# Layer 0's score stacks laid out by four, own buffers for the first projections, and a new order of steps

## The chip, the cores and the metric

The kernel runs on one core of one Trainium2 chip. A core has TensorE (matmuls, with the weight loads counted apart as PEld), VectorE (DVE), ScalarE (ACT), GpSimd (POOL) and SyncE (SP), and 16 DMA engines that move data between the memory, SBUF (128 partitions) and back. The metric is the device time of one execution in microseconds (us). The kernel before takes 1156.94 us, the median of three runs (1156.36 to 1158.35).

## The reference

Two decoder layers are computed on x (2 batches of 512 tokens, 256 wide) and a context (2 x 1024 tokens), all in float32.

```python
# layer 0: 16 heads of 16
x = layernorm(x + attn(x, x, x, ..., causal=True))
x = layernorm(x + attn(x, ctx, ctx, ..., causal=False))
x = layernorm(x + moe(x))            # 8 experts, 2 per token
# layer 1: 4 heads of 64
x = x + mha(x, x); x = x + swiglu(x)
x = x + mha(x, ctx); x = x + swiglu(x)

# attn of layer 0
Q, K, V = q_in @ wq + bq, k_in @ wk + bk, v_in @ wv + bv
scores = einsum('bqhd,bkhd->bhqk', Q, K) / sqrt(16)
if causal: scores = where(tril, scores, -inf)
a = softmax(scores)
o = einsum('bhqk,bkhd->bqhd', a, V) @ wo + bo
```

## The kernel before

The program is one list of steps, and every engine walks the same list in order and does its own part of each step; semaphores tie the parts together. So the order of the list is the order of the instructions on each engine, SyncE's DMAs among them. For layer 0 (segment A, both attentions, some 440 us) the list comes from a string, ORDER, one letter a step, and from `first_layer`, which keeps a queue of steps for each letter: M is a score maximum (one pair of heads, 128 queries), U a pair of exponential units (two heads, 128 keys), P the products with the values, N the turn of an output with its denominators, L a step of projection, residual and normalisation, X the context's transposes, keys and values, Y the keys, queries and values of batch 1. What comes ahead of segment A (x transposed, the four projections of batch 0, values) is written out by hand in `schedule`.

*Score stacks.* Scores must be near float32 in accuracy, but the fast matmul rounds its operands. So each projection is split: ScalarE writes the rounded value with the bias (`high_part`, L1409), DVE the remainder (`split`, L1016), and the product is three parts, high x high, high x low and low x high, laid one above the other on the partitions and summed by a single matmul. Two heads lie in the two halves of 64 partitions. In each half rows 0 to 47 hold the three parts of 16 rows each; rows 48 and 49 hold the shift (minus the row maximum, in two parts) on the query side and ones on the key side. A maximum uses 48 rows (`score_passes`, L651); a unit uses 50 and so yields the score minus its maximum, ready for the exponential.

*How the stacks are written.* Parts stand in parts_r, two buffers by turns, [128 partitions, 2 parts, 512]. For one projection chunk SyncE issues six DMAs (`stack_parts`, L1795): 3 parts x 2 halves, each from 64 partitions to 16 neighbouring ones of the stack in `arena_r`, 4 head pairs x 2 KB each, 128 KB. ScalarE's high part of chunk i waits until the DMAs of chunk i - 2 have landed. Keys of the cross-attention's batch 1 go through memory (scratch_k) and are loaded from there. The rows of ones are copied by DMA from the value tile, which POOL fills with ones (`ones_rows`, L1864); the shift rows are written by four DMAs a group (`shift_store`, L1845) from shift_r, which ScalarE fills from a transposed maximum.

*TensorE's banks.* Steps that need a double bank (projections, maxima, transposes of x, values) take a_bank 0 and 1 by turns and wait until the step two before has been read out (`take_a`, L565); units, context transposes and shifts take three b_banks by turns.

*Start.* ScalarE issues eight small DMAs of the q and k biases, then turns the q and k weights of the self-attention (reorders their columns) once all four weights have come. POOL makes the constants.

## Time and profile before

| | |
|---|---|
| median of 3 runs | 1156.94 us (1156.36 to 1158.35) |
| the profiled execution | 1149.12 us, span 1147.4 us |
| TensorE busy over the span | 975.0 us, 85% |
| DVE | 662.8 us, 58% |
| ACT | 533.9 us, 47% |
| POOL | 102.7 us, 9% |
| DMA, mean rate | 81 GB/s |
| mean granted TensorE clock | 0.918 of full |

The page shows the span in 40 equal slices, each digit a busy share in tenths. In the first slices TensorE has 4, 7, 7, 9, the granted clock 9, 6, 7, 9, and the DMA engines 7, 9, 7, 6. The profiled execution is 7.8 us shorter than the median of the runs; the timelines and windows below are of that one execution, in us from the span's start. In a timeline a row has the start, the length, the engine, the line, the operation with its tiles (out<-in, partitions x elements), how often, and in brackets how long the engine stood idle before and what ended that. SPq and ACTq are the DMA issues of those engines. A matmul on float32 operands appears as two records.

### The profile page before, as it was taken

Reading aid. Unit: us, or ns where it says so; the run is one execution under the profiler, and the core shown is the slowest. Engines: PE = TensorE matmul, PEld = TensorE weight load, DVE = VectorE, ACT = ScalarE, POOL = GpSimd, SP = SyncE. Lnnn points to the kernel's source line nnn. Section 1 sums busy time; section 2 is a strip of 40 time slices with the busy share of each in tenths; the row PEclk is TensorE's granted clock in tenths of the full one; section 3 lists DMA queues with packets and bytes.
Section 4 is the critical chain, followed back from the end, with each engine's and each line's share of the span. In section 5 each row is a group of like instructions: output and inputs, shape, how many; then the busy total and the mean of one; then the engine's idle time right before and its main releaser. Section 6 shows DMA issues by size and latency. Waiting matters only on the chain. (4 is left out here: it accounts for less than half of the span.)

```text
span 1147.4 us, 15326 instructions
## 1 busy us (share of the span) xinstructions
PE 975.0 (85%) x5709; PEld 629.7 (55%) x5709; DVE 662.8 (58%) x1024; ACT 533.9 (47%) x978; POOL 102.7 (9%) x90
## 2 busy tenths in 40 slices
PE   4779888988898877579999991689989989999898
PEld 2434454433333324349999991345468765554686
DVE  1524577897787722546767673456554358765633
ACT  2134434457667772139787870433433323335421
POOL 2200011002000100230000005300020120000200
PEclk9679899999899995679999996789989999999899
DMA  7976713452031000376666742003000190030001
GB/s 143 177 84 89 119 39 56 59 82 48 20 52 51 30 10 10 120 265 207 220 215 220 234 130 87 5 1 111 1 1 1 26 194 1 1 111 1 1 1 37
DMA packets 73466, 93.47 MB, mean 81 GB/s; under 512 B 18696, under 2 KB 53264, under 8 KB 73136
## 3 DMA queue, kind: packets, MB, share of 16 engines
q1 hardware_dynamic: 71216, 88.29, 31.7%
q0 software_dynamic: 1536, 4.20, 1.2%
q8 instruction: 46, 0.75, 0.3%
q14 instruction: 28, 0.23, 0.1%
q10 hardware_dynamic: 640, 0.00, 0.0%
HBM read 65.86 MB, written 17.30 MB: 72 GB/s over the span
## 5 line engine op out<-in xcount | busy, mean ns | idle before, releaser
L1057 DVE TENSOR_REDUCE negmax<-a_bank 128x2 f32<-128x1024 f32 (+2 forms) x240 | 260.8, 1114 | 65.9 <-PE a_bank L700 23.2
L1466 ACT ACTIVATE probs<-b_bank 128x512 f32<-128x512 f32 (+1 forms) x302 | 163.2, 588 | 143.3 <-PE b_bank L739 65.0
L776 PE MATMUL o_bank<-probs,vx 128*32 128x512 f32 (+2 forms) x636 | 127.6, 601 | 5.1 <-ACT probs L1466 4.5
L751 PE MATMUL b_bank<-arena_r 50*128 50x512 f32 (+3 forms) x384 | 89.1, 461 | 35.4 <-ACT probs L1466 15.7
L751 PEld LDWEIGHTS b_bank<-arena_r 50*128 50x128 f32 x384 | 39.2, 192 | 109.0 <-ACT probs L1466 49.6
L696 PE MATMUL a_bank<-arena_r 48*128 48x512 f32 (+3 forms) x384 | 85.5, 452 | 11.8 <-DVE negmax L1057 7.9
L848 PE MATMUL b_bank<-parts_r,arena_r 128*128 128x256 f32 x720 | 89.2, 283 | 2.1 <-ACT probs L1524 1.4
L860 PE MATMUL a_bank<-arena_r 128*128 128x256 f32 x720 | 89.7, 284 | 0.0
L848 PEld LDWEIGHTS b_bank<-parts_r,arena_r 128*128 128x128 f32 x720 | 87.5, 191 | 2.6 <-ACT probs L1524 1.6
L860 PEld LDWEIGHTS a_bank<-arena_r 128*128 128x128 f32 x720 | 87.2, 192 | 0.0
L1259 DVE TENSOR_TENSOR arena_r<-arena,arena_r 128x2048 fp32r<-128x2048 f32 x30 | 67.6, 2289 | 16.2 <-ACT arena_r L1515 16.2
L776 PE MATMUL o_bank<-rest,vx 128*32 128x512 f32 (+3 forms) x162 | 72.2, 549 | 0.1
L776 PE MATMUL o_bank<-prob_more,vx 128*32 128x512 f32 (+3 forms) x162 | 72.3, 549 | 0.0
L696 PEld LDWEIGHTS a_bank<-arena_r 48*128 48x128 f32 x384 | 38.0, 193 | 55.7 <-DVE negmax L1057 32.7
L1466 ACT ACTIVATE rest<-b_bank 128x512 f32<-128x512 f32 (+1 forms) x73 | 41.0, 562 | 57.9 <-PE b_bank L751 24.2
L708 PE MATMUL a_bank<-arena_r 128*128 128x512 f32 x192 | 58.6, 435 | 6.9 <-DVE arena_r L1012 5.7
L1524 ACT ACTIVATE probs<-b_bank,b_slot 128x256 f32<-128x256 f32 x120 | 51.0, 465 | 24.6 <-issue 21.0
L1266 DVE TENSOR_TENSOR arena_r<-probs,arena_r 128x512 fp32r<-128x512 f32 x60 | 41.5, 692 | 35.0 <-ACT arena_r L1531 35.0
L739 PE MATMUL b_bank<-arena_r 128*128 128x512 f32 x192 | 59.0, 417 | 1.1 <-DMA arena_r<-shift_r 1.1
L1515 ACT ACTIVATE arena_r<-arena 128x2048 fp32r<-128x2048 f32 x30 | 55.9, 1906 | 0.1
L708 PEld LDWEIGHTS a_bank<-arena_r 128*128 128x128 f32 x192 | 35.3, 200 | 34.3 <-DVE negmax L1057 14.9
L921 PE MATMUL b_bank<-arena_r 128*128 128x512 f32 x192 | 50.2, 397 | 3.6 <-DVE arena_r L1313 3.6
(187 smaller groups left out, 1448.5 us busy)
## 6 DMA issues: line engine op xcount, KB each, us to landing
arena<-in_L_xattn_e_w SPq DMA_DIRECT2D x30, 1024.0 KB, 5.4
arena_r<-parts_r SPq DMA_DIRECT2D x96, 128.0 KB, 5.2
arena_r<-scratch_kr SPq DMA_DIRECT2D x24, 256.0 KB, 10.1
scratch_kr<-parts_r SPq DMA_DIRECT2D x8, 512.0 KB, 3.2
sent<-in_ctx SPq DMA_DIRECT2D x15, 256.0 KB, 3.0
oT<-sent SPq DMA_DIRECT2D x15, 256.0 KB, 4.0
arena_r<-scratch_k SPq DMA_DIRECT2D x24, 128.0 KB, 8.2
arena<-in_ctx SPq DMA_DIRECT2D x2, 1024.0 KB, 12.8
```

Of the source, the lines that this page charges most:

```text
L696: mm = pe.matmul(pair[:, e * S:e * S + n], q, k, start=True, stop=not a.causal)
L708: mm = pe.matmul(pair[:, at:at + n], q, k, start=(i == 0), stop=(i == len(ps) - 1))
L739: mm = pe.matmul(bank[:, 0:w], k, q, start=(i == 0), stop=(i == len(ps) - 1))
L751: mm = pe.matmul(banks[e][:, i * w:(i + 1) * w], k, q, start=True, stop=not a.causal, skip_group_check=i > 0)
L776: mm = pe.matmul(o_bank[at:at + w, q0:S], v_head(a, v_tile(a, b, kt), g * a.G + j), p, start=(kt == 0), stop=(kt == a.KT - 1), tile_positi ...
L848: mm = pe.matmul(bank[:, 0:SLOT], w[m][:, c, f * P:(f + 1) * P], slot_x(s % 2, n)[:, c, :], start=(i == 0), stop=(i == 3 * DC - 1))
L860: mm = pe.matmul(pair[:, t * D:(t + 1) * D], slot_hid(s % 2, m)[:, f, t * P:(t + 1) * P], w[n][:, f, :], start=(i == 0), stop=(i == 3 * FC ...
L1057: dve.tensor_reduce(negmax[:, gi % 2, half, qt, j:j + a.per_job], scores, AX.X, ALU.max, negate=True).then_inc(*a_free.next(step))
L1259: dve.tensor_tensor(w(s % 2, 1), w(s % 2), w(s % 2, 0).bitcast(F32), ALU.subtract)\
L1466: act.activation(prob_bufs[n % ring][:, 0:w], b_slot(key)[:, 0:w], ACT.Exp, scale=a.scale)\
L1515: act.activation(w(s % 2, 0), w(s % 2), ACT.Identity).then_inc(*act_done.next((kind, s)))
L1524: act.activation(slot_gelu[:, f, :], b_slot(key)[:, 0:SLOT], ACT.Gelu, bias=b1S[s % 2][:, f:f + 1]).then_inc(*b_free.next(key))
```

## The change

It does five things.

1. The three parts, and the fourth row for the shift or the ones, are interleaved by four: part r of a chunk goes to rows r, r + 4, r + 8, ... of all 128 partitions, and rows 3 and 7 of each half (SHIFT + 4r) carry the shift. A part is then a single DMA from 128 partitions onto 32 of them (three a chunk instead of six), and every score matmul, a maximum's too, uses the whole 64 rows of its half. So for maxima the shift rows of the query stack must be zero and the remaining fourth rows must be finite: DVE and POOL clear the query stacks and set the key stacks to one at the start (one DVE and four POOL memsets of 4096 elements), a DMA of 32 partitions copies ones for the cross-attention's batch 0, and two small DMAs zero the shift rows again ahead of each query chunk of the cross-attention. Shift rows go out by two DMAs a group.
2. The first four projections have buffers of their own: chunks 2 and 3 use `first_parts`, which lies on `probs`; the first exponential waits until these have left.
3. The weights of k and of q have semaphores of their own, k comes first, and ScalarE issues the q biases after the weights are turned. The router, gain and expert bias loads ("small") and the rows have own steps.
4. TensorE starts with nine matmuls on constants (`keep_clock`).
5. ORDER is new and takes in the start: S are the steps of batch 0 that stood in `schedule`, R the loads.

The diff, cut to what bears on this:

```diff
-SCORE_ROWS = 48
+WAYS = 4
+SHIFT = 3
 ORDER = (
-    "MMMMMMMMMMMMMMMXMUMUYMUPMUMUYXYPUMMUPPMUMYXNUXMMMXPUMUMMMXPXUMUYPPMMYYUXNUPUMMUYPMUPMXUPMUMUXMPUMMMU"
+    "RSSSRRSSSXSSSMMMMXMMMMMXMMXMYYUSUYMMMRUYYMMPMUMXUPMUPMMUMPMUXUPMMMUXXUMPMUPMMUNPMUXMUPMYUMMUYYPUMMUN"
...
+    kinds["R"] = [[("load", x)] for x in ("ctx0", "ctx1", "wca0", "bias_ca", "rows", "small")]
+    kinds["S"] += [[("turn_x", 0)]] + [[("split", "sa0", x, 0, c)] for c in range(DC) for x in "kq"]
+    kinds["S"] += [[("turn_x", 1)]] + [[("v", "sa0", 0, t)] for t in range(TB)]
...
+def part_buffer(i):
+    return i if i < 4 else i % 2
+def parts_before(i):
+    return i - 4 if i < 6 else i - 2
...
+            def keep_clock(n):
+                for _ in range(n):
+                    pe.matmul(o_bank[:, :], onesb[:, :], onesb[:, :].unsqueeze(1).to_broadcast([P, S // P, P]),
+                              start=True, stop=True)
...
-                rows = slice(HALF * (h % 2), HALF * (h % 2) + SCORE_ROWS + (2 if with_shift else 0))
+                rows = slice(HALF * (h % 2), HALF * (h % 2) + HALF)
...
+            keep_clock(9)
...
+            dve.memset(arena_r[:, 0:4096].bitcast(F32), 0.0).then_inc(*vec.next("zeros_of_q"))
...
-                if i >= 2:
-                    act.wait_ge(*part_out[i % 2].when(i - 2))
+                if i >= 4:
+                    act.wait_ge(*part_out[part_buffer(i)].when(parts_before(i)))
...
+                if (seg, n) == ("A", 0):
+                    for i in (2, 3):
+                        act.wait_ge(*part_out[i].when(i))
...
+            bias_of("k")
             act.wait_ge(*pool_done.when("minus_half"))
...
+            turn_weights("k")
+            turn_weights("q")
+            bias_of("q")
...
+            pool.memset(arena_r[:, 16384:20480].bitcast(F32), 1.0).then_inc(*pool_done.next("ones_of_k"))
             pool.memset(vx[:, :], 1.0).then_inc(*pool_done.next("ones_of_v"))
...
+            for at, value in ((20480, 1.0), (4096, 0.0), (12288, 1.0)):
+                pool.memset(arena_r[:, at:at + 4096].bitcast(F32), value).then_inc(*pool_done.next("more_ones"))
...
+                if name == "ca0" and which == "q":
+                    n, z = stack_at(a, which, u, c), SHIFT + WAYS * 2
+                    for r in range(2):
+                        to = SHIFT + WAYS * r
+                        sp.dma_start(as_words(n[to:to + HALF + 1:HALF]), as_words(n[z:z + HALF + 1:HALF]))\
+                          .then_inc(*part_out[part_buffer(i)].next(i, 16))
                 for r, part in enumerate(QUERY_PARTS if which == "q" else KEY_PARTS):
-                    for e in range(2):
-                        src = parts_r[HALF * e:HALF * e + HALF, i % 2, part, :].bitcast(F32)
-                        sp.dma_start(stack_rows(a, which, u, c, e, r), src).then_inc(*part_out[i % 2].next(i, 16))
+                    sp.dma_start(as_words(stack_at(a, which, u, c)[r:P:WAYS]), parts_of(i)[:, part, :].bitcast(F32))\
+                      .then_inc(*part_out[part_buffer(i)].next(i, 16))
...
+                    if step[1] == "sa0":
+                        sp.wait_ge(*vec.when("zeros_of_q"))
+                        sp.wait_ge(*pool_done.when("more_ones" if step[3] else "ones_of_k"))
```

SyncE's queue at the start. In these rows `parts_r` and `first_parts` are projections on their way to the stacks in `arena_r`, `in_ctx` is the context, `ca_w` the cross-attention's weights. Before, behind the loads of x and of the self-attention's weights:

```order
L1767 DMA xtok<-in_x 128x4x256
L1868 DMA arena_r<-vx 2x4096 x6
L1807 DMA arena_r<-parts_r 16x4x512 x12
L1767 DMA arena<-in_ctx 128x8x256
L1807 DMA arena_r<-parts_r 16x4x512 x12
L1767 DMA arena<-in_ctx 128x8x256
L1767 DMA wset<-in_L_xattn_ca_wq 128x2x256
L1767 DMA wset<-in_L_xattn_ca_wk 128x2x256
L1767 DMA wset<-in_L_xattn_ca_wv 128x2x256
L1767 DMA wset<-in_L_xattn_ca_wo 128x2x256
```

Now, at the same place:

```order
L1816 DMA xtok<-in_x 128x4x256
L1816 DMA arena<-in_ctx 128x8x256
L1857 DMA arena_r<-parts_r 32x4x512 x6
L1816 DMA arena<-in_ctx 128x8x256
L1816 DMA wset<-in_L_xattn_ca_wq 128x2x256
L1816 DMA wset<-in_L_xattn_ca_wk 128x2x256
L1816 DMA wset<-in_L_xattn_ca_wv 128x2x256
L1816 DMA wset<-in_L_xattn_ca_wo 128x2x256
L1857 DMA arena_r<-first_parts 32x4x512 x6
L1910 DMA arena_r<-shift_r 2x2x512 x2
```

The first context half moves ahead of the first stacks, the second half and the weights between those of chunk 0 and chunk 1; the copies of ones from `vx` are gone.

TensorE at the start. L592 and L614 are the transposes of x, L604 and L626 those of the context, L629 and L657 the projections, L647 and L675 the values, L696 and L726 the first maximum. Before:

```order
L592 MATMUL a_bank<-ident,xtok 128x128 x8
L629 MATMUL a_bank<-xT,oT 128x512 x8
L592 MATMUL a_bank<-ident,xtok 128x128 x8
L647 MATMUL a_bank<-wset,xT 128x256 x8
L696 MATMUL a_bank<-arena_r 128x128 x2
```

Now:

```order
L606 MATMUL o_bank<-onesb 128x512 x9
L614 MATMUL a_bank<-ident,xtok 128x128 x8
L657 MATMUL a_bank<-xT,oT 128x512 x8
L614 MATMUL a_bank<-ident,xtok 128x128 x8
L626 MATMUL b_bank<-ident,arena 128x128 x8
L675 MATMUL a_bank<-wset,xT 128x256 x6
L726 MATMUL a_bank<-arena_r 128x128 x2
```

Nine matmuls on constants come first, a context transpose stands ahead of the values, and one of the four values goes behind the first maximum.

TensorE at the first unit (L751 and L780, its mask L755 and L784), before:

```order
L604 MATMUL b_bank<-ident,arena 128x128 x8
L696 MATMUL a_bank<-arena_r 128x512 x2
L700 MATMUL a_bank<-mask_q,pick 128x128 x4
L751 MATMUL b_bank<-arena_r 128x512 x2
L755 MATMUL b_bank<-mask_k,pick 128x128 x4
L696 MATMUL a_bank<-arena_r 128x128 x2
```

Now:

```order
L626 MATMUL b_bank<-ident,arena 128x128 x8
L726 MATMUL a_bank<-arena_r 128x512 x2
L730 MATMUL a_bank<-mask_q,pick 128x128 x4
L657 MATMUL a_bank<-xT,oT 128x512 x4
L780 MATMUL b_bank<-arena_r 128x512 x2
L784 MATMUL b_bank<-mask_k,pick 128x128 x4
L675 MATMUL a_bank<-wset,xT 128x256 x2
L780 MATMUL b_bank<-arena_r 128x512 x2
```

Before, 16 maxima and one context transpose stand ahead of the first unit; now 12 maxima, all four context transposes and two projections of batch 1.

## Rows read from the trace of the kernel before

**Rows 1.** Windows: length, busy of PE, PEld, DVE, ACT, POOL; PEclk, DMA, GB/s.

```profile
0.00:38.80 38.80, 19.67 (x48) 11.87 (x48) 6.63 (x9) 6.45 (x10) 11.95 (x22) 0.82 0.82 155
38.80:55.10 16.30, 13.02 (x109) 7.81 (x108) 11.95 (x18) 1.78 (x3) 1.34 (x3) 0.69 0.88 176
45.00:62.00 17.00, 15.41 (x86) 8.29 (x86) 8.35 (x14) 4.24 (x8) 2.33 (x4) 0.50 0.71 175
55.10:119.00 63.90, 51.24 (x389) 27.30 (x385) 23.76 (x43) 24.74 (x48) 0.99 (x2) 0.85 0.73 91
75.70:86.00 10.30, 6.74 (x45) 3.91 (x46) 2.54 (x4) 2.77 (x5) 0.00 (x0) 0.51 0.71 98
103.00:119.00 16.00, 11.31 (x87) 5.98 (x81) 5.69 (x12) 6.61 (x13) 0.00 (x0) 0.93 1.08 127
116.70:123.50 6.80, 4.96 (x32) 3.33 (x33) 3.62 (x8) 3.41 (x7) 0.00 (x0) 0.51 1.07 132
119.00:440.00 321.00, 280.81 (x1950) 120.98 (x1952) 223.61 (x335) 193.91 (x368) 22.61 (x14) 0.96 0.27 49
```

**Rows 2.** Timeline of TensorE, the first 39 us: start, length, what, idle before.

```profile
4.80 1.94 PE L592 MATMUL a_bank<-ident,xtok 128*128 128x128 f32 x8 [4.80 <-DMA xtok<-in_x]
10.28 9.27 PE L629 MATMUL a_bank<-xT,oT 128*128 128x512 f32 x16 [3.54 <-ACT oT L1605]
26.16 1.94 PE L592 MATMUL a_bank<-ident,xtok 128*128 128x128 f32 x8 [6.62 <-DVE parts_r L1026]
32.28 6.68 PE L647 MATMUL a_bank<-wset,xT 128*128 128x256 f32 x16 [4.17 <-DVE parts_r L1026]
```

**Rows 3.** Timeline of all engines, 0 to 36 us.

```profile
2.67 3.74 POOL L1645 MEMSET vx<- 128x4368 f32 x1
...
3.43 2.55 ACTq L1597 DMA_DIRECT2D biasT_sa_bq<-in_L_xattn_sa_bq  x4
...
6.78 1.22 DVE L997 COPY xT<-a_bank 128x1024 f32<-128x1024 f32 x1 [6.78 <-PE a_bank L592]
...
7.91 2.22 ACT L1605 ACTIVATE oT<-wset 128x256 f32<-128x256 f32 x4 [0.41 <-DMA wset<-in_L_xattn_sa_wo]
...
15.57 7.73 SPq L1807 DMA_DIRECT2D arena_r<-parts_r  x12
...
24.55 0.69 ACT L1424 ACTIVATE parts_r<-a_bank,biasT_sa_bk 128x512 fp32r<-128x512 f32 x1 [7.82 <-DMA arena_r<-parts_r]
25.27 0.75 DVE L1026 SCALAR_TENSOR_TENSOR parts_r<-a_bank,biasT_sa_bk,parts_r 128x512 fp32r<-128x512 f32 x1 [7.76 <-ACT parts_r L1424]
...
30.75 0.69 ACT L1424 ACTIVATE parts_r<-a_bank,biasT_sa_bq 128x512 fp32r<-128x512 f32 x1 [5.52 <-DMA arena_r<-parts_r]
```

**Rows 4.** DMA issues, 0 to 60 us: KB each, median us to landing.

```profile
biasT_sa_bq<-in_L_xattn_sa_bq ACTq DMA_DIRECT2D x4, 0.2 KB, 4.6
```

**Rows 5.** DMA issues, 150 to 440 us.

```profile
arena_r<-parts_r SPq DMA_DIRECT2D x24, 128.0 KB, 4.5
...
scratch_k<-parts_r SPq DMA_DIRECT2D x2, 512.0 KB, 2.7
```

**Rows 6.** DMA issues, 64 to 80 us.

```profile
b1T<-in_L_xattn_e_b SPq DMA_DIRECT2D x1, 32.0 KB, 10.7
```

**Rows 7.** Timeline of all engines, 60 to 80 us.

```profile
64.67 10.30 SPq L1807 DMA_DIRECT2D arena_r<-parts_r  x6
...
66.68 1.98 PE L629 MATMUL a_bank<-xT,oT 128*128 128x512 f32 x4
...
68.50 1.04 PE L604 MATMUL b_bank<-ident,arena 128*128 128x128 f32 x8
...
79.26 0.80 PE L751 MATMUL b_bank<-arena_r 50*128 50x512 f32 x2 [6.90 <-DMA arena_r<-shift_r]
```

**Rows 8.** Timeline of TensorE, 110 to 121 us.

```profile
118.53 0.69 PE L751 MATMUL b_bank<-arena_r 50*128 50x384 f32 x2 [3.40 <-ACT rest L1466]
```

**Rows 9.** Timeline of TensorE, 400 to 410 us.

```profile
402.80 0.50 PE L751 MATMUL b_bank<-arena_r 50*128 50x512 f32 x2 [0.78 <-ACT probs L1466]
```

More of the change, by code:

```diff
@@ L262, in insert @@
         inserts.setdefault(at, []).extend(steps)
-    start = [("turn_x", 0)]
-    for c in range(DC):
-        start += [("split", "sa0", "k", 0, c), ("split", "sa0", "q", 0, c), ("load", "ctx%d" % c)]
-    start += [("load", "wca0"), ("turn_x", 1)] + [("v", "sa0", 0, t) for t in range(TB)]
     parts = {"A": first_layer()}
@@ L275, in schedule @@
     parts["C"] = segment(["ca1"], {36: [("load", "mlp_ca1")], 56: [("prepare", "ca1")]}, 6)
-    steps = start + parts["A"][2] + [("load", "wca1"), ("route", 1), ("moe",)]
+    steps = parts["A"][2] + [("load", "wca1"), ("route", 1), ("moe",)]
     steps += [("combine", 0), ("stats", "moe", 0), ("centre", "moe", 0), ("combine", 1)]
@@ L621, in project_chunk @@
                 w = wset[ATT_NO[name] % 2][:, "qk".index(which)]
-                src = source(name, which == "k" and a.nk != S, u)
+                src = source(None if name == "sa0" else name, which == "k" and a.nk != S, u)
                 key = ("split", name, which, u, c)
@@ L744, in unit @@
                 once("shift_in" + name, shift_in[GROUP_NO[name, b, g] % 2], (name, b, g))
-                once("ones_in", ones_in, "second" if name == "ca0" and b == 0 else "first")
                 both = [("unit", SEGMENT[name], n + e) for e in range(2)]
@@ L1155, in turned @@
                 dve.wait_ge(*a_full.when(step))
+                if step[1:] == ("sa0", 0):
+                    dve.wait_ge(*load["small"].when("all"))
                 for c in range(DC):
@@ L1593, in mlp, with bias_of, turn_weights @@
                     mlp_high_h(name, hf, FC - 1)
-            with nc.allow_non_contiguous_dma(reason="biases onto the partitions, a few kilobytes"):
-                for dst, src in bias_columns_of("sa"):
-                    act.dma_start(dst, src).then_inc(*load["bias"].next("all", 16))
+            def bias_of(which):
+                with nc.allow_non_contiguous_dma(reason="biases onto the partitions, a few kilobytes"):
+                    for dst, src in bias_columns_of("sa", which):
+                        act.dma_start(dst, src).then_inc(*load["bias_" + which].next("all", 16))
+            def turn_weights(which):
+                act.wait_ge(*load["wsa0_" + which].when("all"))
+                for e in range(2):
+                    to, of = turning("sa0", which, e)
+                    act.activation(to, of, ACT.Identity).then_inc(*act_done.next(("turned", which)))
+            bias_of("k")
             act.wait_ge(*pool_done.when("minus_half"))
@@ L1600, in _ @@
             act.wait_ge(*act_done.now())
-            act.wait_ge(*load["wsa0"].when("all"))
-            for which in "kq":
-                for e in range(2):
-                    to, of = turning("sa0", which, e)
-                    act.activation(to, of, ACT.Identity).then_inc(*act_done.next("turned"))
+            turn_weights("k")
+            turn_weights("q")
+            bias_of("q")
             for step in STEPS:
@@ L1670, in _ @@
             pool.wait_ge(*load["wca0"].when("all"))
-            pool.wait_ge(*act_done.when("turned"))
+            pool.wait_ge(*act_done.when(("turned", "q")))
             for which in "kq":
@@ L1692, in gain_and_bias @@
                 pool.wait_ge(*a_full.when(("turn", name, b)))
+                if (name, b) == ("sa0", 0):
+                    pool.wait_ge(*load["rows"].when("all"))
                 x = xtok[:, b * TB:(b + 1) * TB, :]
@@ L1839, in stack @@
                 for r, part in enumerate(KEY_PARTS):
[L1840 to L1843 removed]
+                    src = scratch_k[part, c * P:(c + 1) * P, t0:t0 + S]
+                    sp.dma_start(as_words(stack_at(a, which, u, c)[r:P:WAYS]), src.rearrange("(d h) t -> d h t", d=2 * a.HD))\
+                      .then_inc(*stack_in[name, b, c].next("all", 16))
             def shift_store(step):
@@ L1923, in _ @@
             loads("x0", [(xtok[:, 0:TB, :], io["x"][0].rearrange("(t p) d -> p t d", p=P))])
-            weights("sa0")
+            for n, x in enumerate("kqvo"):
+                loads("wsa0" + ("_" + x if n < 2 else ""), [(wset[0][:, "qkvo".index(x)],
+                                                            io[L0 + "sa_w" + x].rearrange("(c p) n -> p c n", p=P))])
             loads("bias_rows", [(row[n], io[L0 + n].partition_broadcast(P)) for n in ("sa_bv", "sa_bo")])
             loads("x1", [(xtok[:, TB:NT, :], io["x"][1].rearrange("(t p) d -> p t d", p=P))])
-            sp.wait_ge(*pool_done.when("ones_of_v"))
-            for at in (12288, 16384, 20480):
-                ones_rows("first", at, lambda rows: vx[rows, 0:4096])
             for step in STEPS:
```

114 lines of the change are left out of this document (59 added, 55 removed).

## The prediction

> **What bounds the kernel now.** I read the page's 40 slices first (they send to the first tenth of the span), then windows over the stage that the change touches, then timelines of the holes. Of the 1147.4 us span, layer 0's two attentions take the first 440 or so, and TensorE is the busy engine there. By windows it is busy 19.67 of the first 38.8 us, 13.02 of the next 16.3, 51.24 of 63.9 up to 119 us, and 280.81 of the 321 behind that [rows 1]. So up to 119 us it idles 35.1 us; the 40.2 us of idle behind lie in small pieces, most of them waits like the 0.78 us for ScalarE at 402.80 [rows 9].
>
> The holes of the first 39 us are four: 4.80, 3.54, 6.62 and 4.17 us [rows 2]. The last two have one cause. The first four projections (k and q, chunks 0 and 1) leave through two buffers, so ScalarE's high part of the third waits 7.82 us, and that of the fourth 5.52 us, until stack DMAs have landed [rows 3]; TensorE's order has the transposes of batch 1 and the values behind these projections. The stack DMAs issued from 15.57 us land one split's worth by 24.55, the next by 30.75. In 103 to 119 us, where stack DMAs are nearly all that runs, all DMA engines are busy (1.08) and move only 127 GB/s [rows 1]. A split has 3 parts of 256 KB, 786 thousand bytes, hence 6.2 us of all DMA engines.
>
> Two more holes. At 72.4 TensorE waits 6.90 us for a shift row; its DMA stood in SyncE's queue behind six stack issues that took 10.30 us from 64.67 [rows 7], since the small loads ahead were still being moved: the expert bias alone, 32 KB, took 10.7 us to land [rows 6]. At 115.1 it waits 3.40 us for exponentials that stand in ScalarE's queue behind a high part without a free buffer [rows 8]. And the holes cost a second time: the granted clock is 0.50 in 45 to 62 us, 0.51 in 75.7 to 86 and in 116.7 to 123.5 [rows 1], the 1.2 GHz level, each time behind a stretch in which TensorE stood or worked less. Eight transposes take 1.94 us at that level and 1.04 at the upper one [rows 2, 7].
>
> **The change, part by part.** All sums are against the profiled execution (1149.12 us, span 1147.4); the median of the runs, 1156.94, is 7.8 above it, and the same difference is taken off it.
>
> *The way to the first score matmul.* Before, it follows the values, at 38.96 us (32.28 + 6.68, rows 2). Now, in order: the nine matmuls of keep_clock start when the identity is made, near 2.67, where POOL's next memset begins [rows 3]. No row has their form. Nearest: 16 records of 512 float columns took 9.27 us, of them the first at 0.85 and the rest near 0.43, the two clock levels; I take 9 x 0.43 = 3.9 us for bfloat16 at the low one; ends 1.9 and 7.7. They end at 6.5, past the arrival of x at 4.80. Transposes 1.94, copy 1.22 [rows 3]: projection k0 starts at 9.7 (before: 10.28, when ScalarE had turned all weights, 7.91 to 10.13; now only k's are awaited, about 1.1 us). At the upper clock a projection is 1.98 us [rows 7], high part 0.69, low part 0.75 [rows 3]: k0's parts are ready at 13.2. The high part of q0 has a new wait: the q biases are issued behind the turned q weights, 7.8 to 10.4 (2.55 us, rows 3), and land 4.6 us later [rows 4], at 15.0. Behind that wait stand the high parts of k1 and q1, on which TensorE's banks hang. q0's parts are ready at 16.5, its three DMAs issued by 18.3. The third and fourth splits have buffers of their own and wait for no DMA. Projection q1 follows at 16.5, then transposes of x and of the context (1.04 each at the upper clock) and three values, paced by DVE: the first score matmul is free at 23. Its stack has landed by 18.3 + 4 = 22.3. First term: 38.96 to 23, **-16** (ends -7 and -18; the short end has keep_clock at 7.7 us and the splits at the low clock).
>
> *How long a stack write takes.* Three DMAs from 128 partitions onto 32 that lie four apart replace six from 64 onto 16 neighbouring ones; the bytes are the same. No row shows such a write. Its bounds are the wide DMA from the same tile to memory, 512 KB in 2.7 us, and the old form in a queue with little else, 4.5 us for 128 KB [rows 5]. At 127 GB/s only three issues of some 0.6 us are won; at 512 KB in 2.7 us a split takes 4 us. I take the latter, the row of the same source.
>
> The Trainium skill bears on it (SBUF — State Buffer, section Door 1: The DMA port swizzle): a transfer's rate goes by the ports that its partitions reach, 16 neighbouring ones reach four ports, measured at 104 GB/s; the trace's 127 GB/s roughly agrees. The next but one section ("Can I just issue two DMAs to hit both halves?") holds that only a transfer over all 128 partitions reaches every port, which speaks against the gain: read so, 32 partitions would move at its 189 GB/s, an estimated 4.2 us a split. By either rule the sum stays as it is, since neither delays the first stack beyond a microsecond.
>
> *From there to the first exponential unit.* Before: 38.9 to 55.1, 16 maxima and one context piece, over half of it at the low clock. Now 12 maxima (0.75 us of DVE each, 11.95/16, and some 0.6 of TensorE, rows 1), four context pieces (1.04), two projections (1.98), a value (1.0) and a shift (0.6): 7.2 + 4.2 + 4.0 + 1.0 + 0.6 = 17.0 us of TensorE, with DVE's 9 beneath. The unit starts at 40, 15 us earlier, with 8 us of context pieces, projections and value done ahead and 2.4 of maxima still owed. Of that lead of 5.6 us part goes again to DVE, which must catch up with the maxima: second term **-3** (-5 to 0, if the clock falls again).
>
> *Stalls of 60 to 119 us.* 6.90 + 3.40 are 10.3. Half the stack issues, two shift stores a group for four. The small loads are not gone: they stand further back in SyncE's queue, with a scratch store and a shift store behind them, and can hold that shift as they did the first: **-6** (0 to -10.3). What is late next is DVE's maximum.
>
> *The clock.* 75.7 to 86 and 116.7 to 123.5 had 6.74 and 4.96 us of work [rows 1], half of which is the loss, and the rest of 45 to 62 lost about 2: together 8. I count **-4** (0 to -9).
>
> *At nothing:* score matmuls of 64 rows for 48 or 50 (the columns stay); DVE's memset of 4096 elements before x arrives, under POOL's 3.74 for 4368 [rows 3]; four more POOL memsets of that size, the last ending near 21.6, on which SyncE waits before k1's stack (first needed by maximum 17 and by the first exponential at 40; uncovered, 5 us); the row of ones as one DMA; eight tiny DMAs that set shift rows to zero ahead of the cross-attention's q.
>
> *The new order behind 119 us.* Idle is 40.2 there, and the counts of steps are the same; behind the last maximum stand 20 pairs of units as before, now with six later steps among them. I take 0 (-10 to +15).
>
> Sum: -16 - 3 - 6 - 4 = -29: profiled execution 1120, **median 1128**.
>
> **Rivals.** (a) *The write is no faster:* the engines still need 6.2 us a split. k0 and q0 land near 28, the first maximum comes 11 us earlier instead of 16, and 60 to 119 us stays bound by DMA: -11 - 2 - 1 = -14, **1143**. For it: no row of such a write. Against it: 512 KB from the same source in 2.7 us, so the engines themselves have room. (b) *Given back:* the early work was taken from where it filled waits, and behind 119 us DVE (223.61 of 321 busy) and ScalarE (193.91, rows 1) stop TensorE more often: half of the 29 is lost, **1142**. (c) *Slower:* in the steady part a unit pair waits 0.78 us for ScalarE [rows 9] wherever no maximum or other step stands between. If the new order leaves 50 more of the 176 pairs uncovered, 39 us come back: **1167**; it decides from 38 pairs on (29/0.78). Against it: the letters are mixed as evenly as before. (d) *More:* holes and low clock of 39 to 123 us all go (10.3 + 9 + 5 in place of 13) and the later order wins 4: **1113**. (e) *The first splits do not get free:* a bias or the ones hold q0's high part or k1's stack past 30, and only 8 us are won: **1149**.
>
> **How the numbers follow.** Forecast 0.56, (a) 0.10, (b) 0.14, (c) 0.05, (d) 0.11, (e) 0.04. The forecast's own range is 1118 to 1138. The range to hold 8 in 10 takes in (a) and (b) and nearly (d): 1110 to 1147. Under 0.2% (2.3 us) a change can't be told from none. Faster: all but (c) and the outer end of (e), 0.93; same 0.02; slower 0.05.
>
> **What will show it.** Right: third and fourth high parts without a DMA wait; first score matmul at 21 to 26 us, first exponential near 40; DMA rates over 180 GB/s while stacks move; no TensorE hole over 3 us from 23 to 120 and PEclk mostly 1.00 there; about 40 us of idle in the 321 before the moe stage. Wrong: stack DMAs still at 127 GB/s; the low clock after the start; SyncE's wait for POOL felt on TensorE; an early start, but a moe stage that begins as late as before.

## The result: 1077.5 us, 80 us less than before

| | before | changed |
|---|---|---|
| median, range (4 runs each) | 1157.64 us (1156.36 to 1159.32) | 1077.47 us (1076.46 to 1079.94) |
| ratio, 95% interval | | 0.933 (0.9288 to 0.9373) |
| profiled execution, its span | 1149.12, 1147.4 | 1076.83, 1075.1 |
| mean granted TensorE clock | 0.918 | 0.949 |
| DVE, ACT, POOL busy | 662.8, 533.9, 102.7 | 666.9, 534.2, 116.4 |

The forecast was 1128 us (1110 to 1147). The direction and the mechanisms named up to 119 us held; the clock was priced far too low, the later order was put at nothing, and the time lies below the range. By the profiled executions 72.3 us are gone where 29 were forecast. The other 7.9 come from how the two profiled executions lie among the runs: that of before was a low one of a kernel whose runs in all groups of runs lie between 1141 and 1166, while the changed kernel's own runs lie within 4 us of each other. All ratios are worked out from fast runs alone, those within 1.5% of their kernel's fastest.

### The profile of the changed kernel

Windows of the changed kernel, to be read beside [rows 1] (length; busy PE, PEld, DVE, ACT, POOL; PEclk, DMA, GB/s). The last one ends with the last product of layer 0's attentions, at 371.8 us; before, it stood at 441.8.

```profile
0.00:38.80 38.80, 31.35 (x181) 17.69 (x181) 21.29 (x26) 13.61 (x23) 28.07 (x30) 1.00 0.77 242
38.80:55.10 16.30, 16.12 (x169) 9.02 (x168) 10.54 (x18) 6.52 (x15) 0.00 (x0) 1.00 0.38 137
55.10:119.00 63.90, 63.04 (x616) 33.91 (x616) 44.14 (x90) 33.01 (x66) 1.24 (x2) 1.00 0.44 100
119.00:371.80 252.80, 231.76 (x1544) 97.10 (x1542) 193.95 (x272) 173.86 (x329) 17.55 (x11) 0.99 0.15 50
```

Two things are to be seen. TensorE's idle time up to 119 us is 8.5 us for 35.1, and behind that 21.0 for 40.2. And the clock column reads 1.00 where it read 0.82, 0.69, 0.85: by that column this kernel has no stretch at the 1.2 GHz level before 367 us. So the same attentions need 342.3 us of TensorE busy time (the four windows, nine matmuls on constants included) where they needed 366.4 (to 441.8 us). The whole account of the stage is 24.2 us of busy time and 45.9 us of idle time; all that follows it is 2.3 us shorter.

TensorE's timeline answers to [rows 2]; the waits of the start are 2.67, 1.41 and 2.42 us for 4.80, 3.54, 6.62 and 4.17:

```profile
2.67 3.47 PE L606 MATMUL o_bank<-onesb 128*128 128x512 bf16 x9 [2.67 <-POOL ident L1687]
5.97 1.04 PE L614 MATMUL a_bank<-ident,xtok 128*128 128x128 f32 x8
8.42 5.50 PE L657 MATMUL a_bank<-xT,oT 128*128 128x512 f32 x12 [1.41 <-ACT oT L1642]
16.34 1.98 PE L657 MATMUL a_bank<-xT,oT 128*128 128x512 f32 x4 [2.42 <-DVE parts_r L1056]
...
22.95 0.33 PE L726 MATMUL a_bank<-arena_r 64*128 64x128 f32 x2
...
37.11 0.50 PE L780 MATMUL b_bank<-arena_r 64*128 64x512 f32 x2
```

The first score matmul stands at 22.95 (forecast 23) and the first exponential unit at 37.11 (forecast 40). ScalarE's high parts, from the timeline of all engines, answer to [rows 3]: only the q bias is waited for, and no stack DMA.

```profile
10.95 10.42 POOL L1696 MEMSET arena_r<- 128x4096 f32 x3
...
14.82 0.69 ACT L1457 ACTIVATE parts_r<-a_bank,biasT_sa_bq 128x512 fp32r<-128x512 f32 x1 [3.72 <-DMA biasT_sa_bq<-in_L_xattn_sa_bq]
15.40 0.68 ACT L1457 ACTIVATE first_parts<-a_bank,biasT_sa_bk 128x512 fp32r<-128x512 f32 x1
...
18.37 0.69 ACT L1457 ACTIVATE first_parts<-a_bank,biasT_sa_bq 128x512 fp32r<-128x512 f32 x1 [2.28 <-PE a_bank L657]
```

Two windows in which hardly anything but stack writes moves, the first of the changed kernel and the second of the kernel old_layout below (all that is changed except that the stacks are written as before):

```profile
38.30:40.80 2.50, 2.50 (x19) 1.36 (x17) 1.15 (x3) 1.67 (x4) 0.00 (x0) 1.00 1.00 381
```

```profile
111.00:118.00 7.00, 5.51 (x52) 2.66 (x48) 1.99 (x7) 1.62 (x4) 0.00 (x0) 1.00 1.03 131
```

With all DMA engines busy, 128 partitions onto 32 that lie four apart move at 381 GB/s, and 64 onto 16 neighbours at 131 (127 in [rows 1]). At these rates a split's 786 thousand bytes take an estimated 2.1 us instead of 6.2.

Behind 119 us the waits of TensorE, first before (119 to 440), then changed (119 to 371.8): engine, tile and line, what it waited for; us in total, times, longest us.

```profile
PE b_bank L751 <- ACT probs L1466: 14.8, 25, 0.8
PE b_bank L751 <- ACT rest L1466: 11.0, 14, 3.4
PE a_bank L696 <- DVE negmax L1057: 4.8, 9, 1.1
PE o_bank L776 <- ACT probs L1466: 2.2, 2, 1.2
PE a_bank L696 <- DMA arena_r<-parts_r: 1.4, 1, 1.4
```

```profile
PE b_bank L780 <- ACT probs L1502: 11.5, 24, 0.8
PE b_bank L780 <- ACT rest L1502: 5.6, 9, 2.3
PE a_bank L726 <- DVE negmax L1087: 1.1, 2, 0.7
```

Fewer waits of every kind, and no new one of size: the longest, 2.3 us, comes at 365.9 us, near the stage's end. Units that wait for ScalarE's exponentials give the most, 25.8 us before and 17.1 now; waits for DVE's maxima fall from 4.8 to 1.1, and the products' waits (2.2) are gone.

### The profile page after: what moved, and what is told of

Its sections match the earlier page's. It is cut to its first block and busy times, and to the rows that moved or that the text cites. A ratio compares the mean times of both kernels' runs of the same rounds, so it can differ in the third digit from the quotient of the medians.

```text
span 1075.1 us, 15268 instructions
## 1 busy us (share of the span) xinstructions
PE 948.8 (88%) x5718; PEld 615.0 (57%) x5718; DVE 666.9 (62%) x1025; ACT 534.2 (50%) x978; POOL 116.4 (11%) x94
## 5 line engine op out<-in xcount | busy, mean ns | idle before, releaser
L805 PE MATMUL o_bank<-probs,vx 128*32 128x512 f32 (+2 forms) x636 | 123.8, 582 | 2.3 <-ACT probs L1502 2.3
L780 PE MATMUL b_bank<-arena_r 64*128 64x512 f32 (+3 forms) x384 | 85.5, 443 | 17.8 <-ACT probs L1502 11.5
L780 PEld LDWEIGHTS b_bank<-arena_r 64*128 64x128 f32 x384 | 37.6, 185 | 84.1 <-ACT probs L1502 49.2
L726 PE MATMUL a_bank<-arena_r 64*128 64x512 f32 (+3 forms) x384 | 82.0, 435 | 3.7 <-DVE negmax L1087 1.9
L1291 DVE TENSOR_TENSOR arena_r<-arena,arena_r 128x2048 fp32r<-128x2048 f32 x30 | 67.6, 2289 | 16.2 <-ACT arena_r L1551 16.2
L726 PEld LDWEIGHTS a_bank<-arena_r 64*128 64x128 f32 x384 | 36.4, 184 | 49.9 <-DVE negmax L1087 19.7
L1560 ACT ACTIVATE probs<-b_bank,b_slot 128x256 f32<-128x256 f32 x120 | 51.0, 465 | 24.7 <-issue 22.5
L738 PEld LDWEIGHTS a_bank<-arena_r 128*128 128x128 f32 x192 | 34.6, 197 | 34.5 <-DVE negmax L1087 15.3
```

The lines of the kernel that those rows point to most:

```text
L726: mm = pe.matmul(pair[:, e * S:e * S + n], q, k, start=True, stop=not a.causal)
L738: mm = pe.matmul(pair[:, at:at + n], q, k, start=(i == 0), stop=(i == len(ps) - 1))
L780: mm = pe.matmul(banks[e][:, i * w:(i + 1) * w], k, q, start=True, stop=not a.causal, skip_group_check=i > 0)
L805: mm = pe.matmul(o_bank[at:at + w, q0:S], v_head(a, v_tile(a, b, kt), g * a.G + j), p, start=(kt == 0), stop=(kt == a.KT - 1), tile_positi ...
L1291: dve.tensor_tensor(w(s % 2, 1), w(s % 2), w(s % 2, 0).bitcast(F32), ALU.subtract)\
```

## The experiments

Theory at first: the start, the faster stack write and the cleared holes give the gain, the low clock goes with the holes, and the later order gives little. Main rival: the new order itself carries much of it. Each kernel's ratio is to runs of the kernel before beside which it ran (medians 1152.8 to 1156.4). The stage is layer 0's two attentions, up to their last product. Maxima are counted by DVE's reductions, each at its start. TensorE idle and busy times are those of one profiled execution; what follows the stage is the same work in all kernels and took 702 to 707 us in these executions, so a few us of a total can come from there.

**The two large parts, each taken back.** old_order has the changed kernel's everything but the order, and old_layout its order with the former stacks:

```diff
 ORDER = (        # old_order: the start as it must be, then the former string
-    "RSSSRRSSSXSSSMMMMXMMMMMXMMXMYYUSUYMMMRUYY...
+    "SSSRSSRRRSSSSSMMMMMMMMMMMMMMMXMURRMUYMUPM...
```

> The changed kernel with the order of steps of before (its string, with the start's steps and the loads set in front as they stood), all else changed. Theory O (the new order saves most of the 80 us, since it keeps TensorE fed behind 120 us too): 1105 to 1125 us, idle of TensorE behind 119 us back near 40 us. Theory W (the narrow stack writes held DMA engines, SyncE and ScalarE, and with them the clock): 1083 to 1095, holes up to 150 us stay away, PEclk near 1.00 there.

Measured 1108.22 us (1103.85 to 1111.91), ratio 0.9603 (0.9556 to 0.9651).

```diff
-    sp.dma_start(as_words(stack_at(a, which, u, c)[r:P:WAYS]), parts_of(i)[:, part, :].bitcast(F32))
+    for e in range(2):      # old_layout; shift rows 48 and 49, four stores a group
+        r0 = HALF * e + r * a.HD
+        sp.dma_start(as_words(stack_at(a, which, u, c)[r0:r0 + a.HD]), src)
```

> The changed kernel with the old places of the parts: 48 rows of three parts and two shift rows in each half, six stack DMAs a chunk onto 16 neighbouring partitions, four shift stores a group; order, buffers, clears and start as changed. Theory W: the DMA engines are full at 127 GB/s again, high parts wait for buffers, holes and low clock come back: 1105 to 1130. Theory O: 1080 to 1092, first score matmul near 28 us.

Measured 1109.46 us (1107.62 to 1110.27), ratio 0.9621 (0.9582 to 0.9661). Its first score matmul, from TensorE's timeline, and the 20.5 us behind the start, from the windows:

```profile
28.54 0.48 PE L726 MATMUL a_bank<-arena_r 48*128 48x128 f32 x2 [5.50 <-DMA arena_r<-parts_r]
```

```profile
25.50:46.00 20.50, 17.34 (x102) 11.34 (x103) 10.10 (x14) 4.17 (x7) 3.90 (x5) 0.50 1.06 187
```

Behind the hole of 5.50 us TensorE works 20.5 us at the 1.2 GHz level. So each part is worth some 31 us on top of the other, far more than the first theory gave the order.

Two things in the trace of old_order tell what its 31 us hold. The former string also has the rows and the small loads early: they are issued from 35 us on, where the changed kernel issues them from 97 us, and a unit behind them waits 3.08 us for its shift row at 55 us. These loads have experiments of their own below, but no kernel has the former order with late loads. And the clock falls without a hole. From 21.7 to 27 us old_order runs maxima back to back, waits for DVE at most 0.67 us at a time and is busy 3.51 of 5.3 us; the ten us behind that are at the 1.2 GHz level:

```profile
27.00:37.20 10.20, 8.90 (x60) 5.45 (x60) 7.41 (x11) 1.19 (x2) 2.46 (x5) 0.51 0.77 222
```

The changed kernel has context transposes between its maxima there, is busy 9.65 of the 10.6 us from 22.9 on, and its clock reads 1.00.

**Both taken back** (buffers, early k weights, keep_clock and the memsets stay):

> The changed kernel with the old order and the old layout together; buffers, start and clears stay changed. If the costs of order (31 us) and layout (32) add up, 1135 to 1145. If they overlap (both filled the same waits of the first 150 us), 1115 to 1130. What is left to the kernel before is the worth of buffers and start: first score matmul near 30 instead of 39 says 8 to 15 us.

Measured 1153.71 us (1143.92 to 1157.64), ratio 1.0023 (0.9982 to 1.0063): no difference from before, although its first score matmul comes 10.4 us earlier. Neither expected range holds it. From TensorE's timeline:

```profile
28.46 0.47 PE L726 MATMUL a_bank<-arena_r 48*128 48x128 f32 x2 [5.96 <-DMA arena_r<-parts_r]
...
53.18 0.80 PE L780 MATMUL b_bank<-arena_r 50*128 50x512 f32 x2 [7.28 <-DMA arena_r<-shift_r]
...
76.90 0.79 PE L780 MATMUL b_bank<-arena_r 50*128 50x512 f32 x2 [6.89 <-DMA arena_r<-shift_r]
...
115.96 0.45 PE L780 MATMUL b_bank<-arena_r 50*128 50x384 f32 x2 [3.44 <-ACT rest L1502]
```

Most of the start's lead runs into holes for shift rows: of 10.4 us the 32nd maximum has 2.6 left (102.1 us here, 104.7 before), the 48th 3.2 and the 64th 3.4. The two traces keep some 3 to 5 us to the stage's end, but both are of low executions, and by the medians nothing is left. From this kernel the layout alone gives 45.5 us (old_order), the order with its place for the loads 44.3 (old_layout), both 76.2. They overlap by 13.6, and no gain of the rest can be seen without them.

**The small parts of the start.** two_buffers gives the first splits no buffers of their own, no_keep leaves out the nine matmuls, bias_first issues the q biases ahead of the turned weights:

```diff
-    return i if i < 4 else i % 2        # two_buffers; and every split waits for i - 2
+    return i % 2
-            keep_clock(9)               # no_keep
             turn_weights("k")           # bias_first
+            bias_of("q")
             turn_weights("q")
-            bias_of("q")
```

> The changed kernel with two buffers for all projections. k1's high part then waits for k0's three DMAs, q1's for q0's. With fast writes both theories say 2 to 6 us: first score matmul near 26 to 28 us, 1079 to 1084. If the buffers carry the gain of the start (the forecast's first term), 1088 to 1093.

> The changed kernel without the nine matmuls on constants. Transposes start at 4.8 us, but they and the first projections run at 1.2 GHz; ScalarE's wait for the q biases hides most of that. First score matmul within 1 us of 23: 1077 to 1079. If the clock's state at the start carries on, a low stretch follows in 20 to 40 us: 1082 to 1086.

> The changed kernel with the q biases issued ahead of the turning of the weights, right behind the k biases. q0's high part no longer waits 3.7 us for them; the weights are turned some 1.3 us later, behind the issue and the table load. TensorE's 2.4 us wait at 13.9 us should go: first score matmul at 21 to 22 us, 1075 to 1077 beside 1077.5; within noise if the start's lead is lost to DVE's maxima.

Measured: two_buffers 1081.16 us (1079.56 to 1081.34), 3.7 above the changed kernel; no_keep 1078.47 (1077.02 to 1079.65), ratio 0.9361 (0.9322 to 0.94); bias_first 1077.81 (1072.64 to 1083.36), ratio 0.932 (0.9275 to 0.9365). The last two can't be told from the changed kernel. In bias_first the wait of 2.42 us is gone and the first maximum starts at 20.65, 2.3 us earlier; the 48th comes at 97.3 us for 99.1, and the stage ends 1.8 us earlier too. The medians, 1077.81 and 1077.47, don't show these 1.8 us, which is within their noise. In two_buffers the third and fourth high parts wait for a stack DMA only briefly:

```profile
16.95 0.69 ACT L1457 ACTIVATE parts_r<-a_bank,biasT_sa_bk 128x512 fp32r<-128x512 f32 x1 [1.93 <-DMA arena_r<-parts_r]
...
19.92 0.69 ACT L1457 ACTIVATE parts_r<-a_bank,biasT_sa_bq 128x512 fp32r<-128x512 f32 x1 [2.28 <-DMA arena_r<-parts_r]
```

So with the fast write the own buffers hardly matter: these waits were 7.82 and 5.52 us before [rows 3].

**Is it the rate of a write, or the engines it reaches?** six writes the new rows with two DMAs a part, each from 64 partitions onto 16 rows four apart within one half:

```diff
+    for e in range(2):
+        src = parts_of(i)[HALF * e:HALF * e + HALF, part, :].bitcast(F32)
+        sp.dma_start(as_words(stack_at(a, which, u, c)[HALF * e + r:HALF * e + HALF:WAYS]), src)
```

> The changed kernel with each part written by two DMAs: from 64 partitions onto 16 that lie four apart in one half, 128 KB each; bytes, places and order as changed. If the spread of the written partitions made the write fast, the pair still moves well over 127 GB/s (200 to 350) and the time stays under 1083 us, with only issues added. If a single DMA per part is what made it fast, the rate falls back to 127 GB/s and the time nears that of the old layout, 1100 to 1110.

Measured 1079.94 us (1076.26 to 1081.21), ratio 0.9365 (0.927 to 0.9459). The slices of its DMA view, 60 to 90 us (0.75 us each: busy tenths, GB/s):

```profile
DMA  0005565510455631665554049300001000556655
GB/s 0 0 11 205 205 210 199 210 27 3 147 202 194 224 112 57 208 208 199 213 197 158 0 177 380 142 11 11 0 0 22 0 0 0 199 210 210 210 194 199
```

Half the DMA engines are busy and some 205 GB/s move. Source (64 partitions), size and number of these DMAs are those of the old layout; only the written partitions lie otherwise, and the rate goes from 131 GB/s with all engines busy to 205 with half of them. That is half the rate of the single DMA, and the median is only 2.5 us higher, with ranges that overlap: what had to go was the 127 GB/s.

**The low clock of the start, filled.** fill is old_layout with 26 matmuls on constants ahead of the first maximum:

```diff
+                if not filled_once:
+                    filled_once.append(1)
+                    keep_clock(26)
```

> The old-layout variant with 26 more matmuls on constants right ahead of the first score maximum, where TensorE waits 5.5 us for the stack; they take some 5.6 us and shorten no wait. Compare with that variant's 1109.5 us. If the low clock costs by itself (its 20.5 us stretch from 25 us on goes), 1099 to 1105 and the first 16 maxima end 4 to 8 us sooner. If the DMA engines pace this stretch whatever the clock, 1107 to 1112.

Measured 1109.17 us (1103.97 to 1111.36), ratio 0.9582 (0.9539 to 0.9626): no gain over old_layout by the medians. The 25 to 46 us window shows the clock restored, 0.92 for 0.51:

```profile
25.00:46.00 21.00, 20.07 (x134) 11.00 (x132) 10.92 (x16) 4.64 (x8) 4.78 (x6) 0.92 0.84 168
```

The trace says more than the medians. The first maximum comes 1.9 us later than in old_layout (30.48 for 28.54), since the 26 matmuls end late; the 16th comes 2.8 us earlier, the 32nd 5.3 (90.3 for 95.5), the 64th 6.2 (156.5 for 162.7), and the stage ends at 399.9 us for 405.6. What lies behind the stage then takes 706.5 us for 702.9. So the executions profiled show some 6 us won in the stage, the medians of 1109.17 and 1109.46 show none, and whether the DMAs or the clock pace this stretch stays open.

**Where in the order.** small_early puts the rows and small loads (R) some 50 us earlier, from the 49th and 53rd maximum to right behind the biases of the cross-attention; small_late_before is the kernel before with only its small loads moved back, behind the 26th pair of units (from 58 to 132 us):

```diff
-    "...SUYMMMRUYYMMPM...MPURMNM...LLPRMLM..."
+    "...SUYMMMRRRUYYMMPM...MPUMNM...LLPMLM..."                                   # small_early
-    behind = {units[1]: [("load", "rows")], (
+    behind = {units[1]: [("load", "rows")], units[51]: [("load", "small")], (    # small_late_before
```

> The changed kernel with the loads of rows and small biases right behind those of the cross-attention's biases, near 45 us, instead of 80 to 100 us later. If the tiny packets of these loads hold SyncE and with it a stack write or a shift row as they did before, a hole of 3 to 8 us comes and perhaps a low clock: 1081 to 1090. If fast stack writes leave room for them, 1076 to 1079.

> The kernel before with one edit: router, gain and expert-bias loads (ten and more DMAs of tiny packets) move from behind the first unit pair to behind the 26th, some 50 us on. In the changed kernel the like cost 16 us. Theory: they hold SyncE, the 6.90 us wait at 72 us goes and with it the low clock from 75.7: 1140 to 1150 beside 1155 to 1157. Rival: with narrow stack writes the DMA engines are full anyway and the wait moves to another stack: 1152 to 1158.

Measured: small_early 1093.89 us (1090.83 to 1097.2), ratio 0.9504 (0.9402 to 0.9606), more than the 1090 expected at most; small_late_before 1139.72 (1134.41 to 1150.96), ratio 0.9864 (0.9801 to 0.9928), at the lower end of what was expected. In both the loads cost some 16.5 us where they are early, by the medians; for small_late_before the interval leaves 8 to 23 us. The hole in small_early, from TensorE's timeline, and SyncE's queue ahead of it:

```profile
64.58 0.79 PE L780 MATMUL b_bank<-arena_r 64*128 64x512 f32 x2 [11.30 <-DMA arena_r<-shift_r]
```

```profile
55.10 1.77 SPq L1816 DMA_DIRECT2D b1T<-in_L_xattn_e_b  x1
56.91 5.47 SPq L1910 DMA_DIRECT2D arena_r<-shift_r  x2
62.49 11.59 SPq L1857 DMA_DIRECT2D arena_r<-parts_r  x6
```

The stack writes behind them move some 380 GB/s again, but the queue is held up by loads of 1 to 32 KB in tiny packets, and the shift issue alone, 1.2 us elsewhere, takes 5.47. From 57 to 62 us the DMA engines read as fully busy while 7 GB/s move. From 58 to 68.2 us the granted clock is 0.50. In small_late_before the 6.90 us hole [rows 7] shrinks to 1.30, the clock reads 1.00 from 70 to 84 us, and the 3.40 us hole [rows 8] stays:

```profile
73.07 0.50 PE L751 MATMUL b_bank<-arena_r 50*128 50x512 f32 x2 [1.30 <-DMA arena_r<-shift_r]
...
109.58 0.69 PE L751 MATMUL b_bank<-arena_r 50*128 50x384 f32 x2 [3.40 <-ACT rest L1468]
```

**The later order.** early_new and mid_new have the new order up to the 60th and 125th maximum and the former one behind it, late_new the reverse at the 60th, and tail is early_new with the new string's end:

```diff
+    first = OA[:k]                  # k: where the 60th (125th) M ends; late_new: the former string's
+    ORDER = first + (the other string, less the letters that first has used)
```

> The changed kernel with the new order up to its 60th maximum (some 115 us) and the rest of the steps as the old order has them. Theory E (the order's gain is made in the first 120 us, where the stack writes and the context's work stand): 1078 to 1088. Theory S (the steady part gains on its own): 1092 to 1105.

> The variant with the new order up to the 60th maximum and the old one behind, but with the new order's end: behind the last maximum 15 L steps in place of 9 stand between the unit pairs, six of them taken from earlier. That variant took 1093.7, the changed kernel 1077.5. If the six steps in the end's waits carry the late gain, 1078 to 1083; if it is the even rhythm of maxima and units over 250 us, 1089 to 1094.

> The changed kernel with the order of before up to the 60th maximum and the new one behind it. New order to the 60th maximum with the old behind measured 1093.7, the old order throughout 1108.2, the new one 1077.5. Theory (the two halves of the order add up, and the later half gives its 16 us by waits of TensorE on the maxima and exponentials, wherever the early half ends): 1092, and of 180 to 330 us about 12 us of TensorE idle, as in the changed kernel, where the kernel with the old later order has 19. Rival (the later half only pays when the early half has run ahead, as a store of finished maxima to draw on): 1100 to 1108.

> The changed kernel with the new order up to the 125th maximum (near 210 us) and the order of before behind it. Theory (the later half's 16 us come as small waits spread evenly over 120 to 370 us, so that each stretch of new order keeps its share): 1086, with some 4 us of TensorE idle in each 50 us before the splice and 6 to 7 behind it. Rival 1 (one place between the 60th and 125th maximum carries them): 1078. Rival 2 (one place behind the 125th carries them): 1093.

Measured:

| kernel | us (range) | ratio (interval) | idle, 120 us to the stage's end |
|---|---|---|---|
| changed | 1077.47 (1076.46 to 1079.94) | 0.933 (0.9288 to 0.9373) | 21.0 |
| mid_new | 1091.03 (1088.84 to 1092.67) | 0.952 (0.9452 to 0.9588) | 30.8 |
| early_new | 1093.68 (1090.48 to 1093.81) | 0.9495 (0.9405 to 0.9585) | 35.5 |
| tail | 1093.64 (1092.23 to 1098.13) | 0.9456 (0.9414 to 0.9498) | 35.1 |
| late_new | 1096.99 (1095.41 to 1098.32) | 0.9574 (0.9508 to 0.964) | 26.2 |
| old_order | 1108.22 (1103.85 to 1111.91) | 0.9603 (0.9556 to 0.9651) | 37.5 |

The stages end at 371.8, 381.9, 385.6, 388.4, 390.9 and 402.8 us, in the table's order. The new later half takes 16.2 us off early_new and 11.2 off old_order (13.8 and 11.9 by the stage's ends): it needs no early lead, so late_new's rival falls, though its 1092 was 5 us too low. Some reserve is due: late_new and mid_new ran in another group of runs than the rest, and by the ratios, whose intervals are wide, late_new can't be told from old_order nor mid_new from early_new. The early half, old_order against early_new, gives 14.5 us; it includes the later place of the rows and small loads, which small_early prices at 16.4 in the changed kernel. By the stage's ends these two are 17.2 and 12.4 us. So the loads' place can be most of what the early half gives, and its order proper has no price of its own. That the six steps in the end's waits carry the late gain is refuted by tail, which takes as long as early_new.

The same part of the trace, 180 to 330 us, shows what it is. The waits of TensorE there in the changed kernel, then in mid_new, then in late_new (longer ones first, a few small kinds left out):

```profile
PE b_bank L780 <- ACT probs L1502: 6.9, 15, 0.8
PE b_bank L780 <- ACT rest L1502: 3.0, 7, 0.6
PE a_bank L726 <- DVE negmax L1087: 0.7, 1, 0.7
```

```profile
PE b_bank L780 <- ACT probs L1502: 6.4, 12, 0.8
PE b_bank L780 <- ACT rest L1502: 3.8, 7, 0.8
PE a_bank L726 <- DVE negmax L1087: 3.5, 6, 1.1
PE o_bank L805 <- ACT probs L1502: 1.0, 1, 1.0
```

```profile
PE b_bank L780 <- ACT probs L1502: 6.6, 14, 0.8
PE b_bank L780 <- ACT rest L1502: 2.5, 5, 0.6
PE a_bank L726 <- DVE negmax L1087: 0.7, 1, 0.7
```

Where the new order runs, a maximum waits for DVE once in 150 us; where the former runs (and in mid_new, which has it for two thirds of them), six or seven times, and products wait for exponentials besides. In idle time of the 150 us: changed 11.6, late_new 10.9, mid_new 16.5, early_new 19.4, old_order 18.2. mid_new idles 3.2 us of 180 to 230, as the changed kernel does, and 6.1 and 7.1 of the next two 50 us: small waits, spread evenly where the order is old. But its 1091 is above the 1086 expected: by the medians most of the 16 us, 13.6, lie behind the 125th maximum. By idle time the split is less uneven, 4.7 us ahead of it and 9.8 behind, and by the stage's ends 3.7 and 10.1. How much each stretch of the order gives isn't settled closer than that.

## Why the forecast was wrong

*The first score matmul and the first unit, -16 and -3.* Right, the second 3 us better than said: 22.95 and 37.11 us stand for 23 and 40. Of the inputs, the nine matmuls took 3.47 us (3.9 taken), the q bias let the high part go at 14.82 (15.0), POOL's last memset ended at 21.37 (21.6), and nothing waited for it. But both_old shows that such a lead isn't a gain by itself: of its 10.4 us some 3 were left by the 32nd maximum, and none can be seen in its median. That the lead counted here because the stretch behind was cleared as well is the likely reading; the sum, added term by term, didn't say so. No run shows what the start alone gives once the rest is changed: two_buffers (3.7 us) and bias_first shift it by 1.6 and 2.3 us only.

*How long a stack write takes.* The value, 512 KB in 2.7 us, was the right kind, and the truth was better: 381 GB/s. Rival (a) falls. The Trainium skill (SBUF — State Buffer, section "Can I just issue two DMAs to hit both halves?") says that only one transfer over all 128 partitions hits every port, from which the prediction read 189 GB/s. The trace differs: 32 partitions four apart moved at 381 with all 16 engines busy, 16 within a half at 205 with half of them busy. It agrees in kind with the rule of the Trainium skill's section Door 1, as the prediction gives it: the rate goes by the ports that the partitions reach. Its 104 GB/s for 16 neighbours stand beside 131 here, where DMAs to both halves are in flight at once. The sum erred in taking the write's rate as worth only the waits at the start. old_layout against the changed kernel prices the layout at 32 us: holes and low clock come back up to its last hole of 3.26 us at 120 us, and by the 48th maximum (130.2 us against 99.1) 31 of the 32 are lost.

*Stalls of 60 to 119 us, -6.* The window idles 0.9 us for 12.7, so 11.8 went. Idle time to 119 us fell by 26.6 in all, and the three terms together said 25. The small loads were named as the cause of the larger hole, and rightly so; small_late_before gives 16.7 us for them alone (8 to 23), where the hole shrinks by 5.6 and the clock of 0.51 behind it has gone as well, worth 3.4 us in [rows 1]. The stage's end, 434.7 us for 441.7, shows 7 us; the rest of the medians' 16.7 isn't accounted for.

*The clock, -4 (0 to -9).* The first step that failed: the term was sized at 4, and busy time fell by 24.2 us. It looked at three low stretches and priced them at 8. Its own group had more: 1 - PEclk times length in the four large windows [rows 1] is 7.0 + 5.1 + 9.6 + 12.8 = 34.5 us, which is 69 us at half clock. Times each window's own busy share (0.51, 0.80, 0.80, 0.87) this is 26.5 us of busy time lost. The same product taken every 5 us to the stage's end gives 26.2 before, 1.5 changed, 10.4 in old_order, 24.2 in old_layout and 21.7 in both_old; busy time less this loss is 340.2, 340.8, 341.6, 340.1 and 342.1 us. So the kernels' work is the same within 2 us, and what their busy times differ by is the clock. Neither part alone brings it back: against both_old the layout alone gives 11 us of it, the order alone none, both 20. The forecast even shortened its 8 to 4 although it expected the holes to go. But holes aren't all: the 10 us at 0.51 in old_order follow maxima run back to back, and so does the stretch from 45 us before, ahead of which TensorE was busy 4.17 of 6.2 us.

*The order behind 119 us, 0 (-10 to +15).* The second step that failed: idle fell by 19.2, past the forecast's end. old_order, with 37.5 us of idle there for 21.0, shows that the order does it. "The letters are mixed as evenly as before" was read from counts of steps. By kind, 8.7 of the 19.2 are units that no longer wait for ScalarE and 3.7 maxima that no longer wait for DVE; the waits of before, 25.8 us in 39 and 4.8 in 9, were there to be read. Which neighbours in the string cause them (a maximum placed before DVE has finished the one two steps ahead, a product right behind its exponential, units without a step between) is argued from these waits and was not tried one by one. Rivals (b) and (c) fall. (c) had the right place, units that wait 0.78 us for ScalarE, with the wrong sign. (d) had the right signs, and was bounded by 1113 as its clock was 9 and its order 4.

In sum: 29 forecast, plus 20.2 (clock), 19.2 (order), 1.6 (idle to 119) and 2.3 (behind the stage) is 72.3. By medians the place of the two profiled executions among their runs adds the last 7.9: the sum took it that the changed kernel's would lie as far below its median as that of before, and it lies only 0.6 below.

*At nothing.* Right where tried: matmuls of 64 rows, the memsets and the zeroed shift rows left no wait on TensorE's timeline. keep_clock did speed up the start (in no_keep the first transposes take 1.94 us for 1.04 and the four projections 9.32 for 7.48, although the clock column reads 1.00 in both), but the first maximum came at 22.54 without it and 22.95 with it: the changed kernel waits 2.42 us more for the q bias.

## What to carry to other kernels

Price the low clock from the windows' column, (1 - clock) times length times busy share, window by window over the whole stage, and not hole by hole: that is the most that can come back, 26 us here, and 24.7 did. Look at stretches of many short waits too, not only at holes. A lead at the start is worth what the next bottleneck lets through: the start alone gave nothing that the medians show, while either of the two later constraints (write rate, order) gave some 45 us alone and both 76, less than their sum. For a new order compare the waits by kind, not the counts, and check which DMA issues the order moves along.

## What the runs showed of the hardware that was not expected

- A DMA onto 32 partitions four apart, from 128, moves 381 GB/s at full use of the 16 engines; the same bytes onto 16 neighbours in each half 131 GB/s at the same use, onto 16 four apart in each half 205 GB/s at half use.
- Tiny packets block more than themselves: with the expert bias (32 KB) in flight a shift issue of SyncE took 5.47 us for 1.2, and for 5 us the DMA engines read as fully busy at 7 GB/s (small_early, 57 to 62 us).
- The granted clock fell to 0.51 for 10 us in old_order behind 5.3 us of maxima with no wait over 0.67 us, TensorE busy 3.51 of them.
- DVE's and POOL's memsets of 128 x 4096 ran at the same time, 3.47 and 3.51 us; POOL's was as fast as each of its three without DVE's beside it (10.42 together).
